# Row probabilities made once and turned by TensorE, in place of two sets of scores, in the first attention of a fused transformer kernel

### Which function is being tuned?

```
q = fp8(layernorm(x)) @ fp8(W_Q) + b_Q        k, v = fp8(ctx) @ fp8(W_K / W_V) + b_K / b_V
scores  = q k^T / sqrt(64), causal: keys after the query are masked
pattern = softmax(scores)                      # over the keys
x = x + (pattern v) W_O + b_O                  # 16 heads joined
```

### Which lines change?

Each head's scores are made once, with queries on partitions, in both parts (`Q1` against `K1` and `K2`; `Q2` is gone). The rows stand in three sets, in this order: the 512-column row block, the 384-column one, then the two short ones. For each row block VectorE takes the negated maximum, and ScalarE takes the exponential with that maximum as its bias and the row's sum as a second output (`accum_out`): four ACTIVATEs. VectorE inverts the sums. The 512-column block is scaled by VectorE (`scale_last`), the other three by GpSimd (`scale_probs`), in place. TensorE turns the ten 128x128 blocks of probabilities (`turn_probs`); ScalarE copies 1024 of the turned columns to SBUF and VectorE 256. `weigh_v` is as before, but what it gives is already normalised, and ScalarE copies it out with V's bias. Gone are `score_cols`, `turn_max`, `max_part`, `copy_q`, `add_probs`, `weigh_ones`, the logarithm and its exponential, and `z_part`.

The loop over batches becomes one list of steps over all 128 heads. V's pieces, the turning of the next batch's x and ctx and the output projection (four parts for each batch) are spread over a batch's 16 steps, all through one PSUM bank (`OUT`): each use waits until the one before it has been copied out (`out_taken`). `xnT`, `ctxT` and `V` get a second buffer. V's bias is added after the weighing, the factor 1/8 goes into W_Q and b_Q once, and x of batch 0 is loaded earlier.

The core of the diff:

```diff
+    LEAD = 3
+    SETS = ((3,), (2,), (0, 1))
+        V_AT = {(6, SECOND): 0, (7, FIRST): 1, (8, SECOND): 2, (10, SECOND): 3,
+                (12, SECOND): 4, (13, FIRST): 5, (14, SECOND): 6, (15, FIRST): 7}
+        OUT_AT = {(1, FIRST): (1, 1, 0), (3, FIRST): (1, 1, 1), (9, FIRST): (0, 0, 0), (11, FIRST): (0, 0, 1)}
 GpSimd
+            def scale_probs(n):
+                for k, blocks in enumerate(SETS):
+                    if k == 0:
+                        continue
+                    pool.wait_ge(inv_ready, ALL_SETS * n + k + 1)
+                    for qt in blocks:
+                        part = row_probs[:, n % 2, PROBS_AT[qt]:PROBS_AT[qt] + (qt + 1) * P]
+                        pool.tensor_scalar(part, part, sums_inv[:, n % 2, qt:qt + 1], None, ALU.mult).then_inc(scaled, 1)
 VectorE
+            stages_of_batch = (ctx_low, ctx_size, ctx_big, ctx_join, statistics, None, normalise, x_low, x_wide)
+            for n, i, h in steps(-LEAD):
+                    k_part(n + LEAD - 1)
+                    row_max(n + 1)
+                    invert_sums(n + 1, 0)
+                    take_turned(n)
+                    scale_last(n + 1)
+                    invert_sums(n + 1, 1)
+                    invert_sums(n + 1, 2)
+                    q_part(n + LEAD)
+                    if out_part(n, place):
+                        add_out(*out_part(n, place))
+                if n >= 0 and i + 1 < B and h < len(stages_of_batch) and stages_of_batch[h]:
+                    stages_of_batch[h](i + 1)
 ScalarE
+                        act.activation(row_probs[:, n % 2, to:to + w], ps[:, at:at + w], ACT.Exp,
+                                       bias=minus_max[:, n % 2, qt:qt + 1],
+                                       accum_out=sums[:, n % 2, qt:qt + 1]).then_inc(exp_ready, 1)
...
+            for n, i, h in steps(-LEAD):
+                    k_part(n + LEAD - 1)
+                    exponent(n + 1)
+                    q_part(n + LEAD)
+                    take_turned(n)
+                    take_z(pair_of(n))
...
 TensorE
+            for n, i, h in steps(-LEAD):
+                    project_k(n + LEAD - 1)      # waits q_lo of the same head
+                    score_rows(n + 1)            # set by set, waits until the exponential of head n has read it
+                    turn_probs(n)                # waits for both scalings of head n
+                    project_q(n + LEAD)
...
+                        pe.wait_ge(*out_taken)   # ahead of weigh_v, turn_x, turn_ctx, project_v, project_out
```

More of the change, by code:

```diff
@@ L254, in phase_l0_attention @@
[L254 to L270, removed]
+        x_ld, ctx_ld = [sem(f"x_ld_{i}") for i in range(B)], sem("ctx_ld")
+        dve_steps, pool_steps = sem("dve_steps"), sem("pool_steps")
@@ L272, in phase_l0_attention, with steps @@
+        inv_ready, scaled, last_scaled = sem("inv_ready"), sem("scaled"), sem("last_scaled")
+        turned_013, turned_2, taken_013, taken_2 = (sem(n) for n in ("turned_013", "turned_2", "taken_013", "taken_2"))
+        z_psum, z_ready = sem("z_psum"), sem("z_ready")
+        out_psum, bias_added, x_done = sem("out_psum"), sem("bias_added"), sem("x_done")
         stack.callback(sem.clear)
         block = stack.enter_context(nc.Block())
+        def steps(first):
+            for n in range(first, N + 4):
+                yield n, n // H, n % H
@@ new lines, in is_head, with pair_of, out_part @@
+        def is_head(n):
+            return 0 <= n < N
+        def pair_of(n):
+            return n // 2 - 1 if n % 2 == 0 and 2 <= n <= N else None
+        FIRST, SECOND = 0, 1
+        V_AT = {(6, SECOND): 0, (7, FIRST): 1, (8, SECOND): 2, (10, SECOND): 3,
+                (12, SECOND): 4, (13, FIRST): 5, (14, SECOND): 6, (15, FIRST): 7}
+        OUT_AT = {(1, FIRST): (1, 1, 0), (3, FIRST): (1, 1, 1), (9, FIRST): (0, 0, 0), (11, FIRST): (0, 0, 1)}
+        QUAD = NPAIR // 2
+        def out_part(n, place):
+            i, h = n // H, n % H
+            if n < 0 or (h, place) not in OUT_AT:
+                return None
+            back, quad, half = OUT_AT[h, place]
+            return (i - back, quad, half) if 0 <= i - back < B else None
@@ L275, in _, with v_unit, turns_x, turns_ctx @@
+        def v_unit(n, place):
+            i, h = n // H, n % H
+            return (i + 1, V_AT[h, place]) if n >= 0 and i + 1 < B and (h, place) in V_AT else None
+        def turns_x(n, place):
+            return n >= 0 and n // H + 1 < B and (n % H, place) == (9, SECOND)
+        def turns_ctx(n, place):
+            return n >= 0 and n // H + 1 < B and (n % H, place) == (5, FIRST)
         @block.sync
@@ L315, in root @@
+            def root(i):
+                pool.wait_ge(var_ready, i + 1)
                 pool.tensor_scalar(var_eps[:, :], mean_var[:, :, 1], LN_EPS, None, ALU.add).then_inc(pool_steps, 1)
-                pool.wait_ge(pool_steps, nth(i, pool_steps, 1 + off))
-                pool.sem_inc(passed, 1)
+                pool.wait_ge(pool_steps, i + 1)
                 pool.tensor_tensor(rstd[:, :], var_eps[:, :], minus_half[:, :], ALU.pow).then_inc(rstd_ready, 1)
[L320 to L350, removed]
@@ L354, in _ @@
+            root(0)
+            pool.wait_ge(wts_ld, 16 * 8)
+            for t in range(TT):
+                add_bias(0, t)
+            for n, i, h in steps(-1):
+                if is_head(n + 1):
+                    scale_probs(n + 1)
+                if n >= 0 and i + 1 < B:
+                    if h == 5:
+                        root(i + 1)
+                    if 9 <= h < 9 + TT:
+                        add_bias(i + 1, h - 9)
         @block.vector
@@ new lines, in _ @@
+            copy_x(0)
+            copy_ctx(0)
+            for u in range(8):
+                take_v(0, u)
+            for n, i, h in steps(-LEAD):
+                if is_head(n + LEAD - 1) and n > -LEAD:
+                    k_part(n + LEAD - 1)
+                if is_head(n + 1):
+                    exponent(n + 1)
+                if is_head(n + LEAD):
+                    q_part(n + LEAD)
+                if is_head(n):
+                    take_turned(n)
+                if pair_of(n) is not None:
+                    take_z(pair_of(n))
+                for place in (FIRST, SECOND):
+                    if turns_x(n, place):
+                        copy_x(i + 1)
+                    if turns_ctx(n, place):
+                        copy_ctx(i + 1)
+                    if v_unit(n, place):
+                        take_v(*v_unit(n, place))
@@ L634, in project_q, with project_k @@
+            def project_q(m):
+                if m % H == 0:
+                    pe.wait_ge(xnT_ready, m // H + 1)
+                if m:
+                    pe.wait_ge(k_hi, m)
+                    pe.wait_ge(k_lo, m)
+                for c in range(DC):
+                    mm = pe.matmul(ps[:, MISC:MISC + S], wq[:, c, m % H, :, :].rearrange("p e d -> p (e d)"),
+                                   xnT[:, m // H % 2, c, :], start=(c == 0), stop=(c == DC - 1))
                 mm.then_inc(q_psum, 1)
-            def project_k(i, h):
-                pe.wait_ge(q_lo, nth(i, q_lo, h + 1))
+            def project_k(m):
+                if m % H == 0:
+                    pe.wait_ge(ctxT_ready, m // H + 1)
+                pe.wait_ge(q_lo, m + 1)
@@ L644, in _, with score_rows @@
-            turn(0, 0, "ctx")
-            for h in range(2):
-                project_q(0, h)
-                project_k(0, h)
-            def body(i, has_next):
-                def project_v(n):
-                    t, half = n // 2, n % 2
-                    if n >= 2:
-                        pe.wait_ge(v_ready, nth(i, v_ready, n - 1))
-                    else:
-                        pe.wait_ge(probs_ready, nth(i, probs_ready, 0))
-                    at = COLS + 512 * (n % 2)
-                    for c in range(DC):
-                        mm = pe.matmul(ps[:, at:at + 512], ctxT[:, c, t * P:(t + 1) * P],
-                                       wv[:, c, half * 512:(half + 1) * 512], start=(c == 0), stop=(c == DC - 1))
-                    mm.then_inc(v_psum, 1)
-                def score_rows(h):
-                    pe.wait_ge(q_lo, nth(i, q_lo, h + 1))
-                    pe.wait_ge(k_hi, nth(i, k_hi, h + 1))
-                    if h:
-                        pe.wait_ge(max_row, nth(i, max_row, h))
-                    s = h % SLOTS
-                    for qt in range(TT):
+            def score_rows(n):
+                pe.wait_ge(q_lo, n + 1)
+                pe.wait_ge(k_lo, n + 1)
+                s, read = n % SLOTS, 0
+                for blocks in SETS:
+                    read += len(blocks)
+                    if n:
+                        pe.wait_ge(exp_ready, TT * (n - 1) + read)
+                    for qt in blocks:
@@ L671, in score_rows @@
                         at, w = ROWS + ROWS_AT[qt], (qt + 1) * P
                         made = max(w, 2 * P)
```

(43 more changed lines are left out.)

568 lines of the change are left out of this document (235 added, 333 removed).

### What does the profiler show before the change?

One profiled execution on the slowest core, in us unless ns is written; L12 is line 12 of the kernel. 1 busy time (PEld: TensorE's weight loads), 2 busy tenths in 40 slices (PEclk: granted clock), 3 DMA queues, 4 the chain that ended last, 5 costly groups with the idle time before them and its releaser, 6 DMA issues. The chain is left out here.

```text
span 2947.5 us, 48555 instructions
## 1 busy us (share of the span) xinstructions
PE 2503.3 (85%) x16613; PEld 1614.4 (55%) x16613; DVE 1853.9 (63%) x3128; ACT 1492.3 (51%) x2079; POOL 834.5 (28%) x1005
## 2 busy tenths in 40 slices
PE   1899998999989967658999985769999759999998
PEld 0566665666656644423333332335555448888887
DVE  6656556565565538638888864657777446666664
ACT  2646455464554613225777761127666444444443
POOL 2323233232332311111111111111333423444543
PEclk9999999999999977777999996879999869999999
DMA  4000000000000038424333301232222153455542
GB/s 102 15 1 14 0 14 14 0 14 0 7 0 0 1 86 247 156 104 135 109 93 100 109 25 61 70 95 70 77 68 73 32 144 121 150 147 145 142 150 60
DMA packets 178473, 217.59 MB, mean 74 GB/s; under 512 B 45295, under 2 KB 123376, under 8 KB 178320
## 3 DMA queue, kind: packets, MB, share of 16 engines
q1 hardware_dynamic: 162560, 181.16, 20.6%
q0 software_dynamic: 15760, 34.40, 4.8%
HBM read 156.68 MB, written 64.55 MB: 75 GB/s over the span
## 5 line engine op out<-in xcount | busy, mean ns | idle before, releaser
L1088 DVE TENSOR_REDUCE l_maxes<-l_ps 128x2 fp32r<-128x1024 f32 x256 | 311.3, 1222 | 64.8 <-PE l_ps L966 61.5
L328 POOL TENSOR_TENSOR l_added_probs<-l_probs 128x384 f32<-128x384 f32 x128 | 133.3, 1042 | 622.2 <-ACT l_probs L567 622.2
L1141 ACT ACTIVATE l_probs<-l_ps 128x1024 f32<-128x1024 f32 x256 | 258.0, 1022 | 92.2 <-PE l_ps L1005 91.9
L460 DVE TENSOR_REDUCE l_maxes<-l_ps 128x1 fp32r<-128x128 f32 (+3 forms) x512 | 215.0, 482 | 80.2 <-PE l_ps L675 77.3
L1088 DVE TENSOR_REDUCE sa_maxes<-sa_ps 128x2 fp32r<-128x1024 f32 (+3 forms) x256 | 204.1, 821 | 80.4 <-PE sa_ps L974 80.3
L697 PE MATMUL l_ps<-l_Q,l_K 128*128 128x256 f32 (+2 forms) x512 | 204.7, 400 | 8.8 <-DVE l_V L468 6.3
L438 DVE SCALAR_TENSOR_TENSOR l_K<-l_ps,l_bk,l_K 64x512 fp32r<-64x512 f32 x128 | 95.1, 743 | 184.7 <-ACT l_K L541 184.7
L1141 ACT ACTIVATE sa_probs<-sa_ps 128x1024 f32<-128x1024 f32 (+1 forms) x192 | 165.8, 878 | 82.8 <-PE sa_ps L1014 82.8
L567 ACT ACTIVATE l_probs<-l_ps 128x1280 f32<-128x1280 f32 x128 | 157.6, 1231 | 72.7 <-PE l_ps L699 72.7
L560 ACT ACTIVATE l_Q<-l_ps 1x512 fp32r<-1x512 f32 x128 | 74.8, 584 | 204.1 <-PE l_ps L682 204.1
L698 PE MATMUL l_ps<-l_Q,l_K 128*128 128x256 f32 (+2 forms) x512 | 167.6, 327 | 0.0
(11 more groups left out here) (376 smaller groups left out, 6357.6 us busy)
## 6 DMA issues: line engine op xcount, KB each, us to landing
ex_raw<-in_L_ffn_w_dram SPq DMA_DIRECT2D x171, 256.0 KB, 3.6
l_QS<-l_q SPq DMA_DIRECT2D x192, 64.0 KB, 2.2
l_KS<-l_k SPq DMA_DIRECT2D x192, 64.0 KB, 2.2
sa_QS<-sa_q SPq DMA_DIRECT2D x192, 64.0 KB, 2.2
l_v<-kv_V SPq DMA_DIRECT2D x8, 1024.0 KB, 4.3
l_V<-l_v SPq DMA_DIRECT2D x32, 256.0 KB, 2.6
sa_KS<-sa_k SPq DMA_DIRECT2D x192, 32.0 KB, 1.9
X<-in_x_dram SPq DMA_DIRECT2D x8, 512.0 KB, 3.9
```

The costliest lines, as they stand in the source:

```text
L328: pool.tensor_tensor(added, probs[:, s, P:S], probs[:, s, COLS_AT[1]:COLS_AT[1] + S - P], ALU.add).then_inc(add_steps, 1)
L460: ins = dve.tensor_reduce(maxes[:, h % 2, qt:qt + 1], ps[:, at:at + (qt + 1) * P], AX, ALU.max)
L1088: dve.tensor_reduce(self.maxes[:, n % 3, slot:slot + HALF + 1:HALF], ps[:, to:to + 2 * BANK].rearrange("p (e m) -> p e m", e=2)[:, :, off: ...
L1141: act.activation(self.probs[:, n % 4, :, to:to + w], ps[:, at:at + 2 * BANK].rearrange("p (e m) -> p e m", e=2)[:, :, 0:w], ACT.Exp, scale ...
```

### What were the times without the change?

| | |
|---|---|
| time, median of 3 runs | 2950.96 us (2950.46 to 2951.19) |
| time of the profiled execution | 2949.12 us |
| its span, first to last instruction | 2947.5 us |
| first attention, first transpose to last addition to X | 55.07 to 1058.87 us |
| one batch of it, mean of 7 | 123.64 us |
| TensorE clock granted, mean over the span | 0.938 |

### What was predicted before the run?

TensorE bounds the kernel, unevenly; afterwards mostly the VectorE-ScalarE ring. Opening 21, seven batches 839.3, last 87.5 and end 28 give 975.8 against 1003.8; with setup +1 and 1.8 for the runs' median, 2924 us, range 2870 to 2975.

### Did it help?

Change in run time: -1.7%.

The changed kernel takes 2899.32 us, the median of 4 runs (2895.88 to 2902.84); the kernel before took 2950.71 beside it (2947.99 to 2951.19). The ratio is 0.9828 (95% interval 0.9811 to 0.9845): about 51 us gained, where 27 were forecast. The time lies inside the range, the direction is right, and the size of the gain is off by almost half. What follows asks which terms of the sum were wrong.

The account below looks back on a forecast made before the run.

Parts of the forecast that it names:

- the ring: Strictly ordered VectorE and ScalarE work from one project_k to the next: 6.5 us a step, longer than TensorE's even 6.08.
- VectorE's batch work: VectorE's work for the next batch, overrunning in steps 1, 3 and 4 by 0.7, 1.4 and 0.7: 2.8 us a batch.
- the bare steps: A batch's sixteen steps before adding VectorE's work for the next batch and its meetings with GpSimd: 113.4 us.
- dear sums: Rival: each exponential's sum costs ScalarE 0.19 us, not 0.09; 4.4 us a batch, 35 in all, 2959 us; chance 0.14.
- GpSimd too late: Rival: TensorE waits some 0.6 us for GpSimd's scalings in 8 steps a batch; 38 in all, 2962 us; chance 0.10.
- whole meetings: Rival: each VectorE meeting with a GpSimd scaling costs 0.93 us, not 0.46; 30 in all, 2954 us; chance 0.06.
- an output part: One of a batch's four parts of the output projection on TensorE, put at 3.5 us; its step at 7.26.
- half of a middle scaling, 0.46, in each of 8 such steps: 3.7: VectorE's batch work and GpSimd's scalings wait for each other: 0.46 us in 8 steps, 3.7 a batch.
- the clock: Rival: TensorE's granted clock falls to 0.9 in this stage; some 62 us, 2986; chance 0.06, together with unseen waits.
- Opening: Start of the attention: transposes and copies 3, eight pieces of V 5, three lead-in steps 13; 21 us.
- last batch: Eighth batch, without V, turns or next batch: from its third head 9 steps of 6.5 and 4 of 7.26, 87.5 us.
- end: After the last batch's steps: two rings with GpSimd's scaling unhidden 14.5, final weighing and output parts 12.1, hand-overs; 28 us.

Follow-up runs that it names:

- filler: Changed kernel plus sixteen unread TensorE matmuls of 256 columns at the start of steps 0, 6, 8 and 14: 2884.92 us (0.9784 to the kernel before).

### Why was the prediction right and where it missed?

**Right:** the ring takes TensorE's place, and the steps come out near their forecast. Without VectorE's batch work the batches at full clock take 112.8 us against the 113.4 of the bare steps; the sums cost 0.09 each; GpSimd takes 2.72 a head undisturbed and is covered. That shows three rivals wrong: dear sums, GpSimd too late, and whole meetings. One part of the sum was misread: an output part was put at 3.5 where its row gives 5.39 x 16 / 24 = 3.59; its steps came out shorter still, at 7.03 to 7.10.

**The step that failed: "I take half of a middle scaling, 0.46, in each of 8 such steps: 3.7".** It rested on two rows in which VectorE was the one that waited, in rows 10 for a run of GpSimd's memsets from 2361.41 to 2362.63 us, all but one of them begun after it; here GpSimd mostly comes second and waits, under its cover. As time of the kernel the term measured about nothing: 3.7 x 7 = 26 us of the forecast. That this is also the size of the whole miss, 25, is chance, as the other errors nearly cancel: in seven batches the bare steps (4 us) and the batch work (3) were put too high, and the clock, which had no term in the sum, took 12; outside the batches 2.6 more were gained than forecast.

**VectorE's batch work, 2.8 a batch:** 2.4 measured (115.2 with filler less 112.8), so the size was fair, and the places too: the work of steps 1, 3 and 4 cost 0.58, 1.31 and 0.46 where 0.7, 1.4 and 0.7 were forecast.

**The clock:** the forecast had it as a rival for the whole stage, at 0.9. It came in single steps, 0.98 on the mean, and cost 116.65 - (881.87 - 77.42) / 7 = 1.7 us a batch by the filler's starts of `k_part`. It hid part of the error in the meetings.

**The sum again**, by the starts of `k_part` less 0.60 for the projection ahead of it. Opening 23.6 (21 forecast; clock 0.85), seven batches 816.6 (839.3), last batch 88.3 (87.5), end 26.9 (28): 955.4 to the end of the last addition at 1008.48, against 975.8. The first transposes stand at 53.13 in place of 55.07, so the setup gave 1.9 where +1 was forecast; what comes after the attention took 2.0 less. 20.4 + 2.9 + 2.0 = 25.3, which is the difference between -27 and the -52.3 of the profiled executions. The setup's and the rest's causes were not tried.

### What carries over to other kernels?

When two engines share something, a row in which one of them waits says what a meeting costs, not who pays: look in the order of both queues at who issues second, what the other has queued behind its first instruction, and whether the one that waits has cover. Where a change takes TensorE off the bound, look at its granted clock step by step: idle time that costs nothing by itself can make the next step slow, and a shorter step elsewhere can lose its gain that way. A re-ordering that seems worthless is worth another run with that idle time filled.

### What did the runs show of the hardware?

- An exponential with a sum is two instructions; the second lasts 0.19 to 0.21 us but holds ScalarE up by 0.09.
- Filler matmuls that nobody reads, some 1.7 us in four of sixteen steps, made the kernel 14 us faster.
- A GpSimd scaling of 256 columns that began just behind a VectorE pass took 1.36 us in place of 0.92, and 1.88 behind two passes in a row, of which the second began after it; the passes took 0.70 and 0.68, about as without GpSimd's scalings (0.69).
